# A graph-layer kernel: where the extra products of the first steps are accumulated, and when a unit's output is taken

### What is the reference?

```python
def _L1_gnn_ref(x, spatial_encoding, edge_encoding, Wq, Wk, Wv, Wout):   # both encodings are adj
    n, d = x.shape                                                       # 2048, 256
    h = Wq.shape[1] // d                                                 # 8
    q, k, v = ((x @ W).reshape(h, n, d) for W in (Wq, Wk, Wv))
    a = jnp.einsum('hnd,hmd->hnm', q, k) * d ** (-0.5)
    a = a + spatial_encoding + edge_encoding
    mask = spatial_encoding == 0.0
    a = jax.nn.softmax(jnp.where(mask, -1000000.0, a), axis=-1)
    a = jnp.where(mask, 0.0, a)
    out = jnp.einsum('hnm,hmd->hnd', a, v)
    return out.transpose(1, 0, 2).reshape(n, h * d) @ Wout
```

### Which lines change?

For the items up to step 9 (`first_steps`), the extra products go round six banks, the two of their own and the four of `acc`; later ones go round two as before. The first weighted sum waits until the last of them is read out of `acc`. On VectorE, the low half of a step's first extra product is no longer made right after the bias addition in steps 0 to 9 (only in step 10). The two halves of the second unit's q are made in steps 1 and 2 of a head instead of both in step 2. `take_output` stands ahead of the subtraction of its step instead of behind it.

```diff
-    Q_AT = {2: ((1, 0), (1, 1)), 13: ((2, 0),), ...
+    Q_AT = {1: ((1, 0),), 2: ((1, 1),), 13: ((2, 0),), ...
...
+    TURNS = 2 + TPB
+    first_steps = len(FIRST) + sum(len(extras(step)) for step in range(LAG - 1))
+    x_place = [n % TURNS if n < first_steps else n % 2 for n in range(len(at))]
+    x_before = [max((m for m in range(max(0, n - TURNS), n) if x_place[m] == x_place[n]), default=None) for n in range(len(at))]
+    in_acc = max(n for n in range(first_steps) if x_place[n] >= 2)
...
+        x_banks = [extra[0][:], extra[1][:]] + [acc[:, t, :] for t in range(TPB)]
+        x_bank = [x_banks[i] for i in x_place]
...
             def extra_product(item):
-                o = extra[n % 2]
-                if n >= 2:
-                    pe.wait_ge(x_free, n - 1)
+                o = x_bank[n]
+                if x_before[n] is not None:
+                    pe.wait_ge(x_free, x_before[n] + 1)
...
             def attend(p):
-                pe.wait_ge(x_free, at["vp", u // NB, c] + 1)
+                pe.wait_ge(x_free, max(at["vp", u // NB, c], in_acc) + 1)
...
             for step in range(STEPS):
+                if j == LAG - C and u >= 2:
+                    take_output(u - 2)
                 if 0 <= step - BEHIND < PAIRS - TAIL:
                     subtract_max(step - BEHIND)
...
-                if j == LAG - C and u >= 2:
-                    take_output(u - 2)
-                early = extras(step)[:1] if step < LAG else []
+                early = extras(step)[:1] if step == LAG - 1 else []
```

More of the change, by code:

```diff
@@ L690, in layer1 @@
     K_EARLY = C - 2
-    Q_AT = {2: ((1, 0), (1, 1)), 13: ((2, 0),), 14: ((2, 1),), 19: ((3, 0),), 22: ((3, 1),), 28: ((4, 0),), 29: ((4, 1),)}
+    Q_AT = {1: ((1, 0),), 2: ((1, 1),), 13: ((2, 0),), 14: ((2, 1),), 19: ((3, 0),), 22: ((3, 1),), 28: ((4, 0),), 29: ((4, 1),)}
     VT_AT = {3: 0, 4: 1, 5: 2, 6: 3, 7: 4, 9: 5, 10: 6, 11: 7}
@@ L1033, in extra_hi @@
                     return
-                o = halves(extra[n % 2], R)
+                o = x_bank[n].rearrange("p (a b) -> p a b", b=R)
                 act.wait_ge(x_full, n + 1)
@@ L1138, in extra_lo @@
                     cols = slice(nb * TPB, (nb + 1) * TPB)
-                    keys = extra[n % 2][:, 0:2 * TPB].rearrange("p (t o) -> p t o", o=2)[:, :, 0:1]
+                    keys = x_bank[n][:, 0:2 * TPB].rearrange("p (t o) -> p t o", o=2)[:, :, 0:1]
                     total = masked_keys[:, cols].rearrange("p (t o) -> p t o", o=1)
```

### What did one profiled run look like?

One profiled execution on the slowest core, in us unless ns is written; L12 is line 12 of the kernel. 1 busy time (PEld: TensorE's weight loads), 2 busy tenths in 40 slices (PEclk: granted clock), 3 DMA queues, 4 the chain that ended last, 5 costly groups with the idle time before them and its releaser, 6 DMA issues.

```text
span 2177.6 us, 37710 instructions
## 1 busy us (share of the span) xinstructions
PE 2101.2 (96%) x14608; PEld 1948.7 (89%) x14608; DVE 1911.9 (88%) x2517; ACT 1010.3 (46%) x1412; POOL 706.2 (32%) x660
## 2 busy tenths in 40 slices
PE   7999968998999999999999999999999999999996
PEld 6999957888999999999999999999999999999986
DVE  6999968999889898988889888988898889888888
ACT  5788742333444444344443544444444443444334
POOL 0444447666321342124212422143213321332000
PEclk9999989999999999999999999999999999999998
DMA  3544146444322332334223333333223323332211
GB/s 107 197 155 165 66 174 210 154 155 160 117 91 96 109 127 88 102 98 130 93 93 107 117 107 97 97 119 110 93 98 121 112 92 102 112 112 89 83 67 39
DMA packets 93473, 248.32 MB, mean 114 GB/s; under 512 B 13664, under 2 KB 37472, under 8 KB 91136
## 3 DMA queue, kind: packets, MB, share of 16 engines
q1 hardware_dynamic: 71728, 176.74, 24.8%
q0 software_dynamic: 20528, 68.31, 9.6%
q10 hardware_dynamic: 1056, 1.05, 0.1%
HBM read 208.29 MB, written 37.77 MB: 113 GB/s over the span
## 4 chain that ended last, share of the span: by engine, by line
PE 75%; DVE 6%; issue 2%; ACT 0%; POOL 0%; DVEq 0%; ACTq 0%
PE l_acc L995 10%; PE l_acc L997 10%; PE l_acc L996 10%; PE l_score L935 10%; PE l_score L936 10%; PE l_score L937 10%; PE l_extra L935 5%; PE l_extra L937 5%; PE l_extra L936 5%; DVE l_pt_lo L1111 1%; DVE l_ring L1251 1%; DVE l_ring L1188 0%; DVE xt L1251 0%; DVE xt L1188 0%; DVE l_run L1201 0%
## 5 line engine op out<-in xcount | busy, mean ns | idle before, releaser
L995 PE MATMUL l_acc<-l_vp_hi,l_pt_hi 128*128 128x258 f32 x2048 | 583.6, 285 | 14.9 <-DVE x L1277 9.9
L997 PE MATMUL l_acc<-l_vp_hi,l_pt_lo 128*128 128x258 f32 x2048 | 579.3, 283 | 0.0
L996 PE MATMUL l_acc<-l_vp_lo,l_pt_hi 128*128 128x256 f32 x2048 | 576.6, 282 | 0.0
L864 POOL TENSOR_TENSOR l_w_lo<-w_raw,l_w_hi 128x512 fp32r<-128x512 f32 x182 | 291.4, 1601 | 813.2 <-ACT l_w_hi L1027 812.0
L1047 ACT ACTIVATE l_ring<-l_ring 128x1024 f32<-128x1024 f32 x164 | 174.0, 1061 | 538.5 <-DVE l_ring L1251 538.5
L935 PE MATMUL l_score<-l_qt_hi,l_kt_hi 128*128 128x512 f32 x1024 | 408.7, 399 | 6.6 <-DVE l_ring L1188 4.8
L995 PEld LDWEIGHTS l_acc<-l_vp_hi,l_pt_hi 128*128 128x128 f32 x2048 | 388.5, 190 | 20.9 <-issue 10.9
L937 PE MATMUL l_score<-l_qt_hi,l_kt_lo 128*128 128x512 f32 x1024 | 405.8, 396 | 0.0
L936 PE MATMUL l_score<-l_qt_lo,l_kt_hi 128*128 128x512 f32 x1024 | 405.8, 396 | 0.0
L996 PEld LDWEIGHTS l_acc<-l_vp_lo,l_pt_hi 128*128 128x128 f32 x2048 | 390.3, 191 | 3.3
L997 PEld LDWEIGHTS l_acc<-l_vp_hi,l_pt_lo 128*128 128x128 f32 x2048 | 388.7, 190 | 0.0
(11 more groups left out here) (181 smaller groups left out, 4200.2 us busy)
## 6 DMA issues: line engine op xcount, KB each, us to landing
l_bias_t<-bias_scratch SPq DMA_DIRECT2D x224, 512.0 KB, 3.2
l_adj_n<-in_adj_dram SPq DMA_DIRECT2D x8, 2048.0 KB, 8.1
at_scratch<-l_raw SPq DMA_DIRECT2D x64, 256.0 KB, 2.1
l_bias_t<-at_scratch SPq DMA_DIRECT2D x32, 512.0 KB, 3.9
bias_scratch<-l_bias_t POOLq DMA_DIRECT2D x32, 512.0 KB, 3.6
w_raw<-in_L_gnn_Wv_dram POOLq DMA_DIRECT2D x64, 256.0 KB, 3.3
w_raw<-in_L_gnn_Wq_dram POOLq DMA_DIRECT2D x62, 256.0 KB, 3.3
w_raw<-in_L_gnn_Wk_dram POOLq DMA_DIRECT2D x56, 256.0 KB, 3.3
```

Source lines behind the costliest of these rows:

```text
L864: nc.gpsimd.tensor_tensor(lo, w_raw_tile(w), hi.bitcast(f32), ALU.subtract).then_inc(w_lo_pool, 1)
L995: nc.tensor.matmul(acc[:, t, 0:VW], pt_hi[p % 2][:, rc, rows], v_hi, start=first, stop=False)
L996: nc.tensor.matmul(acc[:, t, 0:D], pt_hi[p % 2][:, rc, rows], v_lo, start=False, stop=False)
L997: last = nc.tensor.matmul(acc[:, t, 0:VW], pt_lo[p % 2][:, rc, rows], v_hi, start=False, stop=end)
```

### What were the times without the change?

| | before |
|---|---|
| time, median of 3 runs | 2178.37 us (2175.43 to 2179.64) |
| the profiled execution: its own time, its span | 2179.65 us, 2177.6 us |
| TensorE matmul busy | 2101.2 us (96% of the span) |
| VectorE busy | 1911.9 us (88%) |
| ScalarE, GpSimd busy | 1010.3 us (46%), 706.2 us (32%) |
| mean granted clock of TensorE | 0.989 |
| one subtraction of the maximum, VectorE, L1251 | 1349 ns mean of 164 |
| one row tile of the output taken, VectorE, L1277 (four in a unit) | 476 ns median of 128 |
| one bias addition, VectorE, L1188 | 1221 ns mean of 164 |

### What did the forecast say?

TensorE was taken to bound the whole kernel, VectorE holding it up where the change acts. Terms of 2.0 + 1.1 + 3 + 3.5 = 9.6 us, nine expected to reach the end, gave 2169.5 us, range 2163 to 2177.

### What happened to the run time?

Run time stayed within half a per cent, down by 0.33%.

The changed kernel takes 2169.86 us, the median of 8 runs (2167.24 to 2172.99), beside 2176.88 us of the kernel before in 8 runs (2175.43 to 2179.64): a ratio of 0.9967 with a 95% interval of 0.9957 to 0.9978, which is 7.0 us less, between 4.8 and 9.4. The profiled execution took 2167.24 us, its span is 2165.1 us; as that of the kernel before lies at the upper end of its runs (2179.65 us) and this one at the lower (its runs lie in two groups, 2167.2 to 2168.8 and 2171.0 to 2173.0 us), the two traces lie 12.5 us apart, more than the medians.

A forecast was written before the change was run, and what follows sets the result against it.

The forecast's parts named there:

- Lead-in: Before step 0, TensorE's waits for a bank of 1.44 and 0.57 us go with six banks: 2.0 us.
- The half of q in step 1: In step 1, the moved half of q fills TensorE's 1.12 us wait for the bias addition: 1.1 us.
- Steps 7 to 10: There, 2 us of VectorE's idle time and 1 us for a clock that falls less are won: 3 us.
- the 1 us for a clock that falls less: Part of the 3 us for steps 7 to 10: the granted clock, at 0.91 and 0.83, falls less.
- Ends of units: Four TensorE waits for the output, 9.9 us, each lose a preceding subtraction of 1.2 to 1.3 us: 3.5, at most 5.
- The feared way back: In the no-gain case (2178 us), the delayed subtraction returns what the accumulators gain; chance of within 0.2%: 0.19.

### Why the prediction held, and where its steps did not

The forecast was 2169.5 us, 9 us less than the 2178.37 then known; measured were 2169.86 us and, against the runs of the same series, 7.0 us less (4.8 to 9.4). The main cause is the order of VectorE's work at the ends of units: with the output taken ahead of the subtraction alone, and nothing else changed, the kernel is 5.4 us faster (ratio 0.9979, 0.9968 to 0.9989). The six banks alone give 2.8 us (0.9989, 0.9980 to 0.9998), the moved half of q alone minus 1.2 (1.0008, 0.9999 to 1.0017). Together that is 7.0, the whole, but each part is uncertain by some 2 us, so the sum doesn't show that they add.

- **Lead-in, forecast 2.0 us: right.** Two waits of TensorE for a bank, 1.44 and 0.57 us, were to go, and one of 0.37 us is left. With six banks in the lead-in alone the kernel is 2.4 us faster (0.4 to 4.4).
- **The half of q in step 1, forecast 1.1 us: wrong.** It does fill the 1.12 us in which TensorE waits for the bias addition. But other waits come for it. Moved alone, it puts its low half ahead of the running maximum on VectorE, which then takes 2.81 us instead of 1.23 beside GpSimd's mask addition, and the next mask takes 1.74 us instead of 0.69 beside the split of weights that moves with the product; the count of step 2 waits 1.67 us for that mask. With the whole change, waits of 0.38, 0.47 and 0.70 us follow in steps 3 and 4. The whole change without the move takes 2171.34 us, 6.8 us below before, as much as with it. The step that failed read one engine's wait as free room and didn't ask what else the item moves with it.
- **Steps 7 to 10, forecast 3 us: not borne out.** VectorE's idle time in them was taken as what six banks can give back. Six banks in the lead-in and the steps gain 2.8 us, in the lead-in alone 2.4, so 0.4 us is left for the steps, less than such runs resolve. That VectorE bounds them fits: the counts' waits for vp fell from 7.6 to 2.3 us, and other waits came in their place. No row priced the 1 us for a clock that falls less, and the clock falls in these steps in every kernel. Which scores it meets matters: with six banks alone it met those of step 9, for which VectorE then stood 2.45 us, and at step 12 its trace stands 2.6 us behind that of the whole change without the half of q, which runs the same code up to there. So the size of this term stays open.
- **Ends of units, forecast 3.5 us of at most 5: measured 5.4, but for the most part in another way.** The forecast was that TensorE's waits for the output, 9.9 us, fall by one subtraction each and that this reaches the end. Three of the four did fall by 1.1 to 1.2 us; the fourth, behind the last scores, fell by 1.4, and by 1.3 and 1.4 in two kernels without the move. But a shorter wait of TensorE gains only where VectorE waits for TensorE's scores. That is so in step 251, where VectorE stood 1.40 us before and 0.28 after, a gain of 1.1 us. In step 19 nothing lasted. In step 27 VectorE sets the pace, and step 28 is 1.84 us earlier because the move brings GpSimd's mask addition beside other work: the running maximum takes 1.93 us instead of 2.68, the low half of the exponentials 1.21 instead of 2.53. By step 30 another 1.5 us is won, because the granted clock, which fell to 0.83 some 25 us behind that wait before, stayed at 1.00. With some 0.7 us of small gains over the later heads these make up the 5.2 us that the trace shows between steps 18 and 252. The output taken first in step 27 alone, of 31 such places, makes the kernel 2.5 us faster (0.9989, 0.9980 to 0.9998). So that the term came out near its forecast is in good part luck. The feared way back, a subtraction that comes too late for the exponentials, isn't seen: the waits for their low halves grow by 1.5 us behind the last scores, but they do so in two kernels without the move as well.

So the unit ends gave 2 us more than forecast, q and the first steps 4 to 5 us less, and the gain came out 2 us smaller, 7 instead of 9. The time was still met to 0.4 us, which is luck: these errors offset each other in part, and the kernel before measured 1.5 us lower with its later runs, 2176.88 for 2178.37 us.

The Trainium skill says on the page "TensorE: Matmul & The Clock Gate", Part 1, that the array's clock is gated to 1.2 GHz unless activity releases it, and gives 426.7 ns from start to start for matmuls of 512 columns at that level. The trace agrees: score matmuls at the lower clock start 0.42 to 0.43 us apart, those at the full clock 0.23.

### What carries over to other kernels?

Where a tightly coupled pair of engines alternates, look first at what the follower does between the event that the leader waits for and its release, and put the releasing work first; moving one 1.2 us operation behind it was worth more here (5.4 us) than four extra banks (2.8). Ask then which engine sets the pace in that step: a shorter wait of the leader gained 1.1 us where the follower stood waiting for it (step 251) and nothing that lasted where it didn't (step 19). Look also at what the move brings beside a third engine's work, which was worth 1.84 us in step 27. And when a product is moved into an idle slot, follow its helpers on the other engines, which are moved with it.

### What did the runs show of the hardware?

- Those of VectorE's operations that read no PSUM took at times far longer beside GpSimd's. In the second layer of the kernel before, the running maximum, the low half of the exponentials and the subtraction (128x1024 elements each) took at most 1.23 us in the 441 cases with no more than 0.1 us of GpSimd computation beside them, and up to 2.89 us in the 263 others. The bias addition, which reads the scores from PSUM, took at most 1.23 us in all 256, 56 of them beside GpSimd.
- The granted clock fell to its lower level after stretches in which no single wait of TensorE was longer than 2.3 us: in the kernel before, between 500 and 530 us, the waits were 2.23, 0.60, 0.85 and 1.95 us, and then 8 of the 12 score matmuls of a step ran at the lower level, from 529.4 to 532.8 us. With the output first in step 27, and waits of 1.11, 1.01 and 1.96 us, it did not fall.
- In the lead-in the clock rose after 24 matmuls in the kernel before and after 14 in the changed one, though nothing ahead of them differs: 10 matmuls at 0.21 instead of 0.12 us, some 1.0 us of chance in that pair of traces.
